# Last attention tile by plain stores in halves; routed gate and up with mid features in rows

## Chip, cores and metric

The kernel runs on the 8 NeuronCores of one Trainium2 chip. Each core computes one of the 8 sequences of the batch (4096 tokens of 1024 features) and talks to no other core. The metric is the device time of the slowest core in microseconds (us).

## What is computed

One transformer block with attention and a mixture of experts side by side, both on the same normalised rows, and the residual:

```python
xn = _layernorm(x)                       # x: (8, 4096, 1024) float32
x = x + attn(xn) + ffn(xn)

# attn: one head of 1024 features, no mask
xq, xk, xv = xn @ wq.T, xn @ wk.T, xn @ wv.T
xq, xk = rotary(xq), rotary(xk)
attn = softmax(xq @ xk.T / sqrt(1024)) @ xv @ wo.T

# ffn: 2 shared experts (mid 512), 16 routed experts (mid 256), top 2 of 16
out = sum_n (silu(x @ wg_s[n]) * (x @ wu_s[n])) @ wd_s[n]
w = top2(softmax(x @ router_w)), divided by the sum of the two
h = silu(x @ wg_r[e]) * (x @ wu_r[e]) * w[e]
out = out + sum_e h @ wd_r[e]
```

## The kernel before

Matmul inputs are bf16, sums are float32 in the eight banks of PSUM. The program has three stages that follow each other on every engine: the shared experts, layer norm, router and fused weights wv wo (until about 415 us of the profile); the projections with rotary (until about 765 us); and attention together with the routed experts. The change touches the last stage only.

**The attention loop.** `NSTEP` = 265 steps, `n = 0..264`; tile `i = n // 8` is 128 queries, `s = n % 8` a block of 512 keys. In a step TensorE does the scores of block s (8 matmuls over 512 columns into bank 2 or 3, L856), `weigh(n - 9)`: the product of probabilities and values for the block of nine steps earlier (8 matmuls into banks 4 and 5, L826), and `turn(n - 8)`: four transposes of probabilities (L837), which VectorE copies to `pt` (L994). In the last nine steps there are no scores left. At the first step of a tile VectorE combines the finished tile of two before: `ob = pall[banks 4, 5] * rl + ob` (L984), where `ob` was loaded with the residual x. GpSimd adds `ob` to `out` with an accumulating DMA (L1068); `out` already holds the shared experts' part.

**The routed tiles.** The token slots are grouped by expert in `NRT` = 79 tiles of 128 rows, gathered by GpSimd with indirect DMAs: rows `xg`, gate and up weights `wgu`, down weights `wdb`. `stage(n)` gives each tile t three steps (`what` = 0, 1, 2), from step 6 on, and tile t's down matmuls run in the stages 0 and 1 of tile t+1:

- what 0: first half of the down matmuls of tile t-1 (L874, bank 7), then eight transposes of `xg` (L881, bank 6), which ScalarE copies to `xgt` (L941).
- what 1: gate and up together: 8 matmuls with `xgt` as the loaded operand and 512 columns of `wgu` moving (L892, bank 7); tokens lie in the 128 rows and the 256 + 256 mid features in the columns. Then the second half of the down matmuls of t-1 (L900, bank 6). ScalarE takes the tanh of the gate half (L947), VectorE makes `ta = (tanh + 1) * gate` (L997) and `hh = ta * combine weight * up` (L1002), the weight being one number per row (`w_of`).
- what 2: two transposes of `hh` (L909, bank 6), copied by VectorE to `ht` (L1009), since the down matmuls need the mid features in rows.

ScalarE copies the down results from PSUM to `yb` (L936, L950), and GpSimd adds them to `out` by rows with an accumulating indirect DMA (L1081). All accumulating DMAs, those of `ob` and of `yb`, follow one another: each waits for the landing of the one before (`s_acc`, in the order of the list `added`; `y_done` and `o_done` give a DMA's place in it).

**Order.** Each engine's instructions are written out by step; semaphores join them. SyncE's queue in this stage holds the loads of the next queries (L1098) and of the residual rows into `ob` (L1101), in the order of the tiles. At the end of the block each engine drains and all meet (recorded under L164).

Of the kernel before, what the change touches and what calls it, by code (L numbers as in the profile page):

```python
# [18 lines left out]
S = 4096  # L19
# [66 lines left out]
def build():  # L86
# [572 lines left out]
    def phase_pa(over):  # L659
# [133 lines left out]
        hh = ar.take("a_h", MID_R, BF16)  # L793
        ht = ar.take("a_ht", MID_R, BF16)
# [12 lines left out]
        s_r3, s_r3e, s_y, s_ye = sem(root, "a_r3"), sem(root, "a_r3e"), sem(root, "a_y_"), sem(root, "a_ye")  # L807
        s_own2 = sem(root, "a_own")
        B0 = 6
# [6 lines left out]
        def tensor_a(pe):  # L816
            def weigh(k):
# [5 lines left out]
                for kc in range(4):  # L823
                    for h in range(2):
                        o = (4 * (k % 8) + kc) * 1024 + h * 512
                        mm = pe.matmul(bank(4 + h), pt[k % 3][:, kc * 128:kc * 128 + 128],  # L826
                                       xv[:, o:o + 512],
                                       start=(k % 8 == 0 and kc == 0), stop=(k % 8 == 7 and kc == 3))
# [12 lines left out]
            for n in range(NSTEP):  # L841
# [26 lines left out]
                if what == 0 and 0 <= t <= NRT:  # L868
                    if t >= 1:

                        pe.wait_ge(s_r3e, t)
                        pe.wait_ge(s_wd[(t - 1) % 2], 16 * ((t - 1) // 2 + 1))
                        for m in range(2):
                            mm = pe.matmul(bank(7), ht[:, m * 128:m * 128 + 128],  # L874
                                           wdb[(t - 1) % 2][:, m * D:m * D + 512],
                                           start=(m == 0), stop=(m == 1))
                        mm.then_inc(s_y, 1)
                    if t < NRT:
                        pe.wait_ge(s_xg[t % 2], 16 * (t // 2 + 1))
                        for c in range(NCH):  # L880
# [4 lines left out]
                elif what == 1 and 0 <= t <= NRT:  # L885
                    if t < NRT:
# [4 lines left out]
                        for c in range(NCH):  # L891
                            mm = pe.matmul(bank(7), xgt[:, c * 128:c * 128 + 128],  # L892
                                           wgu[t % 2][:, c * 512:(c + 1) * 512],
                                           start=(c == 0), stop=(c == NCH - 1))
                        mm.then_inc(s_r2, 1)
                    if t >= 1:
                        if t < NRT:
                            pe.wait_ge(s_r1e, t + 1)
                        for m in range(2):
                            mm = pe.matmul(bank(6), ht[:, m * 128:m * 128 + 128],  # L900
# [3 lines left out]
                elif what == 2 and 0 <= t < NRT:  # L904
                    pe.wait_ge(s_h, t + 1)
                    if t >= 1:
                        pe.wait_ge(s_ye, 2 * t)
                    for m in range(2):
# [309 lines left out]
```

## Time and profile before

| | us |
|---|---|
| timed runs | 1971.61, 2320.22, 2348.59 (median 2320.22) |
| the profiled execution: its time | 1965.29 |
| its span on the slowest core (core 6) | 1963.6 |
| spans of the eight cores | 1948.0 to 1963.6 |
| TensorE busy | 1900.6 (97%) |
| VectorE, ScalarE, GpSimd busy | 847.9 (43%), 502.3 (26%), 519.1 (26%) |

The profile is of one execution on its slowest core. PE is TensorE's matmuls, PEld its weight loads, DVE VectorE, ACT ScalarE, POOL GpSimd, SP SyncE; a q behind the name is the engine's queue of instructions that aren't counted as busy. Starts are us from the start of the span. Matmuls are pipelined, so a group's duration reaches over the start of the next one. Some matmul records are missing, so a group of 8 can show 7 or fewer.

### The profile page before, as it was taken

What the parts mean: (1) busy time and instruction counts of PE and PEld (TensorE: products, weight loads), DVE (VectorE), ACT (ScalarE), POOL (GpSimd) and SP (SyncE); (2) the same over time, 40 slices, a digit from 0 to 9 for tenths busy, and PEclk for the clock granted to TensorE, in tenths of its full rate; (3) what the DMA queues carried; (4) which work ended last, traced back from release to release, by engine and by line L of the source; (5) the groups of instructions that cost most, each with busy time, mean ns of one, the idle gap of its engine ahead of it and who ended that gap; (6) DMA issues with size and microseconds to landing.
All of it is one profiled execution on the core that took longest, in us unless ns stands there. A gap on an engine that the chain in (4) does not pass through costs nothing.

```text
span 1963.6 us, 30948 instructions; the slowest of 8 cores (1948.0 to 1963.6 us)
## 1 busy us (share of the span) xinstructions
PE 1900.6 (97%) x10270; PEld 925.2 (47%) x10474; DVE 847.9 (43%) x1779; ACT 502.3 (26%) x812; POOL 519.1 (26%) x541
## 2 busy tenths in 40 slices
PE   4999999999999999999999999999999999999997
PEld 2444444444444444444545454454545454544543
DVE  3434444547777775333333333333333333333332
ACT  4333223211111112223223222322322332232220
POOL 3111001012222101333333333333333333333310
PEclk9999999999999999999999999999999999999999
DMA  9779536544334336767767876788878686675442
GB/s 185 151 180 196 153 97 135 118 131 113 93 101 108 97 99 139 125 124 138 141 126 134 160 137 128 136 160 144 153 137 150 119 160 130 118 149 101 77 70 44
DMA packets 143080, 253.14 MB, mean 129 GB/s; under 512 B 79280, under 2 KB 79568, under 8 KB 138800
## 3 DMA queue, kind: packets, MB, share of 16 engines
q0 software_dynamic: 55472, 145.04, 44.7%
q1 hardware_dynamic: 87456, 106.12, 19.0%
q8 instruction: 90, 1.47, 0.3%
q14 instruction: 62, 0.51, 0.1%
HBM read 367.08 MB, written 92.68 MB: 234 GB/s over the span
## 4 chain that ended last, share of the span: by engine, by line
PE 76%; DMA 12%; DVE 7%; issue 2%; SPq 1%; POOL 0%; ACT 0%; DVEq 0%; ACTq 0%; POOLq 0%
PE pall L826 22%; PE pall L856 21%; DMA q_rows<-p_qst 8%; PE pall L892 7%; PE pall L303 6%; PE pall L320 6%; PE pall L307 5%; PE pall L837 3%; DVE p_rot L746 2%; DVE p_rot L742 2%; PE pall L881 2%; PE pall L900 2%; PE pall L874 2%; PE pall L287 1%; DVE p_qst L744 1%
## 5 line engine op out<-in xcount | busy, mean ns | idle before, releaser
L826 PE MATMUL pall<-xvS,a_pt 128*128 128x512 bf16 x2011 | 479.2, 379 | 4.4 <-DVE a_pt L994 1.9
L965 DVE TENSOR_SCALAR_CACHE_REDUCE a_sc<-pall 128x512 f32<-128x512 f32 x256 | 177.0, 692 | 337.3 <-PE pall L856 282.9
L826 PEld LDWEIGHTS pall<-xvS,a_pt 128*128 128x128 bf16 x2048 | 199.3, 98 | 244.7 <-issue 7.3
L856 PE MATMUL pall<-kallS,a_q 128*128 128x512 bf16 x998 | 239.2, 381 | 1.3
L856 PE MATMUL pall<-kallS,q_first 128*128 128x512 bf16 x1000 | 237.5, 380 | 1.9 <-DVE a_sc L965 0.7
L994 DVE COPY a_pt<-pall 128x512 bf16<-128x512 bf16 x256 | 108.4, 424 | 255.4 <-PE pall L837 255.4
L1081 POOL DMA_INDIRECT out<-a_y,tablS x79 | 127.9, 1619 | 149.8 <-DMA out<-a_o 70.3
L936 ACT COPY a_y<-pall 128x512 f32<-128x512 f32 x79 | 46.2, 585 | 467.3 <-PE pall L874 373.4
L921 ACT ACTIVATE a_pr<-a_sc,smallS 128x1024 bf16<-128x1024 f32 x128 | 145.9, 1143 | 60.2 <-DVE smallS L971 60.2
L892 PE MATMUL pall<-a_wgu,a_xgt 128*128 128x512 bf16 x601 | 145.6, 381 | 4.8 <-DMA a_wgu<-wgu,widxS 3.3
L1031 POOL DMA_INDIRECT a_xg<-xn_rows,tablS x79 | 78.1, 988 | 258.7 <-PE pall L881 149.6
L856 PEld LDWEIGHTS pall<-kallS,q_first 128*128 128x128 bf16 x1024 | 96.7, 98 | 102.9 <-issue 1.2
L856 PEld LDWEIGHTS pall<-kallS,a_q 128*128 128x128 bf16 x1024 | 96.9, 98 | 101.2 <-issue 2.1
L1036 POOL DMA_INDIRECT a_wgu<-wgu,widxS x79 | 79.4, 1005 | 234.6 <-PE pall L892 216.8
L303 PE MATMUL pall<-xvS,s_wg 128*128 128x512 bf16 x493 | 121.2, 386 | 6.9 <-ACT xvS L362 5.3
L307 PE MATMUL pall<-xvS,s_wu 128*128 128x512 bf16 x504 | 120.4, 379 | 0.4
L701 PE MATMUL pall<-xvS,wqS 128*128 128x512 bf16 x503 | 116.8, 383 | 3.8 <-DVE kallS L748 3.4
L320 PE MATMUL pall<-s_wd,s_hs 128*128 128x512 bf16 x502 | 115.9, 384 | 3.1 <-ACT s_dst L378 2.4
L678 PE MATMUL pall<-wvoS,xvS 128*128 128x512 bf16 x500 | 114.8, 380 | 0.6
L701 PE MATMUL pall<-xvS,wkS 128*128 128x512 bf16 x502 | 114.9, 379 | 0.5
L742 DVE TENSOR_TENSOR p_rot<-pall,p_tab 128x1024 f32<-128x1024 f32 x64 | 78.4, 1225 | 85.2 <-DMA q_rows<-p_qst 62.4
L754 POOL DMA_INDIRECT slots<-recS,sidxS x64 | 64.0, 1000 | 193.5 <-PE pall L701 188.6
(128 smaller groups left out, 1910.0 us busy)
## 6 DMA issues: line engine op xcount, KB each, us to landing
p_tab<-tab SPq DMA_DIRECT2D x32, 768.0 KB, 5.0
s_x<-x SPq DMA_DIRECT2D x32, 512.0 KB, 7.8
out<-s_dst SPq DMA_DIRECT2D x64, 256.0 KB, 4.6
a_o<-x SPq DMA_DIRECT2D x32, 512.0 KB, 4.5
out<-a_o POOLq DMA_DIRECT2D x32, 512.0 KB, 6.1
xn_rows<-s_xr SPq DMA_DIRECT2D x32, 256.0 KB, 5.8
q_rows<-p_qst SPq DMA_DIRECT2D x64, 128.0 KB, 4.8
q_first<-q_rows SPq DMA_DIRECT2D x16, 256.0 KB, 3.6
```

Of the source, the lines that this page charges most:

```text
L303: mm = pe.matmul(bank(b), wg[:, m * 1024 + c * 128:m * 1024 + c * 128 + 128], xnt(tt, c), start=(c == 0), stop=(c == NCH - 1))
L307: mm = pe.matmul(bank(b + 1), wu[:, m * 1024 + c * 128:m * 1024 + c * 128 + 128], xnt(tt, c), start=(c == 0), stop=(c == NCH - 1))
L320: mm = pe.matmul(bank(6 + h), hs[tt % 2][:, m * 512 + j * 128:m * 512 + j * 128 + 128], wd[:, m * 1024 + h * 512:m * 1024 + h * 512 + 512] ...
L678: mm = pe.matmul(bank(4 + h), xnt(tt, d)[:, c * 128:c * 128 + 128], wvo[:, d * D + h * 512:d * D + h * 512 + 512], start=(d == 0), stop=(d ...
L701: mm = pe.matmul(bank(pairs[u % 3][half]), w[:, d * D + col:d * D + col + 128], xnt(tt, d), start=(d == 0), stop=(d == NCH - 1))
L742: own.step(dve.tensor_mul(rot[:, :], pall[:, b:b + 1024], tb[:, 0:1024]))
L826: mm = pe.matmul(bank(4 + h), pt[k % 3][:, kc * 128:kc * 128 + 128], xv[:, o:o + 512], start=(k % 8 == 0 and kc == 0), stop=(k % 8 == 7 an ...
L856: mm = pe.matmul(bank(2 + n % 2), qb[i % 2][:, c * 128:c * 128 + 128], kall[:, o:o + 512], start=(c == 0), stop=(c == NCH - 1))
L892: mm = pe.matmul(bank(7), xgt[:, c * 128:c * 128 + 128], wgu[t % 2][:, c * 512:(c + 1) * 512], start=(c == 0), stop=(c == NCH - 1))
L921: act.activation(pr[:, k * 1024:(k + 1) * 1024], sc[:, k * 1024:(k + 1) * 1024], AF.Exp, bias=nmx[i % 2], accum_out=lp[i % 2][:, k:k + 1]) ...
L965: dve.tensor_scalar(sc[:, s * 512:(s + 1) * 512], bank(2 + n % 2), SCALE, None, ALU.mult, ALU.max, accum_out=mx[:, s:s + 1]).then_inc(s_se, 1)
L1081: gp.indirect_dma_start(out_d, bass.IndirectOffsetOnAxis(ap=row_of[:, t - 1, 0:1], axis=0), yb[(t - 1) % 2][:, :], None, compute_op=ALU.ad ...
```

## The change

**Routed tiles.** Gate and up are computed the other way round: a chunk of 128 mid features of `wgu` is the loaded operand and `xgt` (128 tokens) moves, for 4 chunks of mid features times 8 chunks of the hidden dimension, 32 matmuls over 128 columns. Bank 7 then has the mid features in its rows: gate in columns 0 to 255, up in 256 to 511, two chunks each. The product goes straight to `ht`, now two buffers, and the transposes of `hh`, their copy and stage 2 are gone. The combine weight, which is per token, is applied by ScalarE when it takes the down results out of PSUM (`sums`, an Identity activation with a scale per row). The waits that ran over the transposes are replaced: TensorE's first down matmuls wait for the product (`s_h`), and the transposes of `xg` for tile t (bank 6) wait until the second down half of tile t-2 has been copied.

**The last attention tile.** Its residual isn't loaded into `ob`, and it isn't among the accumulating DMAs. When the last accumulation of routed rows has landed, SyncE loads the 128 rows of `out` and of x into `yb[0]` and `yb[1]`, and VectorE adds them at step 261. The last `weigh` runs its matmuls in the order of the halves (4 for bank 4, then 4 for bank 5), VectorE combines each half when it is ready into `yb[0]`, SyncE stores each half plainly, and waits for both to land.

```diff
@@ -790,8 +790,8 @@
         ta = ar.take("a_t", MID_R, F32)
-        hh = ar.take("a_h", MID_R, BF16)
-        ht = ar.take("a_ht", MID_R, BF16)
+        ht = [ar.take("a_ht%d" % i, MID_R, BF16) for i in range(2)]
         ys = Area(XV + 8 * 8192, REG)
@@ -804,8 +804,11 @@
         s_r1, s_r1e, s_r2, s_th, s_h = sem(root, "a_r1"), sem(root, "a_r1e"), sem(root, "a_r2"), sem(root, "a_th"), sem(root, "a_h_")
-        s_r3, s_r3e, s_y, s_ye = sem(root, "a_r3"), sem(root, "a_r3e"), sem(root, "a_y_"), sem(root, "a_ye")
+        s_y, s_ye = sem(root, "a_y_"), sem(root, "a_ye")
         s_own2 = sem(root, "a_own")
+        s_base, s_sum, s_half = sem(root, "a_base"), sem(root, "a_sum"), sem(root, "a_half")
+        s_fin, s_last = sem(root, "a_fin"), sem(root, "a_last")
         B0 = 6
@@ -820,12 +823,16 @@
                     pe.wait_ge(s_oe, k // 8)
-                for kc in range(4):
-                    for h in range(2):
-                        o = (4 * (k % 8) + kc) * 1024 + h * 512
-                        mm = pe.matmul(bank(4 + h), pt[k % 3][:, kc * 128:kc * 128 + 128],
-                                       xv[:, o:o + 512],
-                                       start=(k % 8 == 0 and kc == 0), stop=(k % 8 == 7 and kc == 3))
+                order = [(kc, h) for kc in range(4) for h in range(2)]
+                if k == 8 * NTOK - 1:
+                    order.sort(key=lambda p: p[1])
+                for kc, h in order:
+                    o = (4 * (k % 8) + kc) * 1024 + h * 512
+                    mm = pe.matmul(bank(4 + h), pt[k % 3][:, kc * 128:kc * 128 + 128], xv[:, o:o + 512],
+                                   start=(k % 8 == 0 and kc == 0), stop=(k % 8 == 7 and kc == 3))
+                    if k == 8 * NTOK - 1 and (kc, h) == (3, 0):
+                        mm.then_inc(s_half, 1)
                 mm.then_inc(s_av, 1)
@@ -868,15 +875,17 @@
-                        pe.wait_ge(s_r3e, t)
+                        pe.wait_ge(s_h, t)
                         pe.wait_ge(s_wd[(t - 1) % 2], 16 * ((t - 1) // 2 + 1))
                         for m in range(2):
-                            mm = pe.matmul(bank(7), ht[:, m * 128:m * 128 + 128],
+                            mm = pe.matmul(bank(7), ht[(t - 1) % 2][:, m * 128:m * 128 + 128],
                                            wdb[(t - 1) % 2][:, m * D:m * D + 512],
                                            start=(m == 0), stop=(m == 1))
                         mm.then_inc(s_y, 1)
                     if t < NRT:
                         pe.wait_ge(s_xg[t % 2], 16 * (t // 2 + 1))
+                        if t >= 2:
+                            pe.wait_ge(s_ye, 2 * (t - 1))
                         for c in range(NCH):
@@ -888,29 +897,33 @@
                             pe.wait_ge(s_ye, 2 * t - 1)
-                        for c in range(NCH):
-                            mm = pe.matmul(bank(7), xgt[:, c * 128:c * 128 + 128],
-                                           wgu[t % 2][:, c * 512:(c + 1) * 512],
-                                           start=(c == 0), stop=(c == NCH - 1))
+                        for m in range(4):
+                            for c in range(NCH):
+                                o = c * 512 + m * 128
+                                mm = pe.matmul(bank(7)[:, m * 128:m * 128 + 128], wgu[t % 2][:, o:o + 128],
+                                               xgt[:, c * 128:c * 128 + 128],
+                                               start=(c == 0), stop=(c == NCH - 1))
                         mm.then_inc(s_r2, 1)
                     if t >= 1:
                         if t < NRT:
                             pe.wait_ge(s_r1e, t + 1)
+                        elif t >= 2:
+                            pe.wait_ge(s_ye, 2 * (t - 1))
                         for m in range(2):
-                            mm = pe.matmul(bank(6), ht[:, m * 128:m * 128 + 128],
+                            mm = pe.matmul(bank(6), ht[(t - 1) % 2][:, m * 128:m * 128 + 128],
                                            wdb[(t - 1) % 2][:, m * D + 512:m * D + 1024],
                                            start=(m == 0), stop=(m == 1))
                         mm.then_inc(s_y, 1)
-                elif what == 2 and 0 <= t < NRT:
-                    pe.wait_ge(s_h, t + 1)
-                    if t >= 1:
-                        pe.wait_ge(s_ye, 2 * t)
-                    for m in range(2):
-                        mm = pe.matmul(bank16(6)[:, m * 128:m * 128 + 128], hh[:, m * 128:m * 128 + 128],
-                                       ident, start=True, stop=True, is_transpose=True)
-                    mm.then_inc(s_r3, 1)
         def scalar_a(act):
+            w_of = tabl[:, :].rearrange("p (t c) -> p t c", c=2)
+            def sums(t, h, b):
+                act.activation(yb[t % 2][:, h * 512:h * 512 + 512], bank(b), AF.Identity,
+                               scale=w_of[:, t, 1:2].bitcast(F32)).then_inc(s_ye, 1)
             def expo(i, k):
@@ -933,7 +946,7 @@
                             act.wait_ge(s_acc, 16 * y_done(t - 3))
-                        act.copy(yb[(t - 1) % 2][:, 0:512], bank(7)).then_inc(s_ye, 1)
+                        sums(t - 1, 0, 7)
                     if t < NRT:
@@ -947,14 +960,13 @@
                         act.wait_ge(s_y, 2 * t)
-                        act.copy(yb[(t - 1) % 2][:, 512:1024], bank(6)).then_inc(s_ye, 1)
+                        sums(t - 1, 1, 6)
                 if s == 7 and i < NTOK:
                     expo(i, 0)
                     expo(i, 1)
         def vector_a(dve):
             own = Chain(dve, s_own2)
-            w_of = tabl[:, :].rearrange("p (t c) -> p t c", c=2)
             for n in range(NSTEP):
@@ -976,11 +988,25 @@
                     dve.reciprocal(rl[(i - 1) % 2], rl[(i - 1) % 2]).then_inc(s_rl, 1)
+                if n == 8 * NTOK + 5:
+                    dve.wait_ge(s_base, 32)
+                    dve.tensor_add(yb[1][:, :], yb[1][:, :], yb[0][:, :]).then_inc(s_sum, 1)
                 if s == 0 and i >= 2:
                     a = i - 2
+                    dve.wait_ge(s_rl, a + 1)
+                    if a == NTOK - 1:
+                        dve.wait_ge(s_sum, 1)
+                        for h in range(2):
+                            if h == 0:
+                                dve.wait_ge(s_half, 1)
+                            else:
+                                dve.wait_ge(s_av, 8 * NTOK)
+                            dve.scalar_tensor_tensor(yb[0][:, h * 512:h * 512 + 512], bank(4 + h), rl[a % 2],
+                                                     yb[1][:, h * 512:h * 512 + 512], ALU.mult, ALU.add
+                                                     ).then_inc(s_fin, 1)
+                        continue
                     dve.wait_ge(s_av, 8 * a + 8)
                     dve.wait_ge(s_x, 16 * (a + 1))
-                    dve.wait_ge(s_rl, a + 1)
                     dve.scalar_tensor_tensor(ob[:, :], pall[:, 4 * 512:6 * 512], rl[a % 2], ob[:, :],
@@ -996,24 +1022,17 @@
                                                       ALU.add, ALU.mult))
-                    if t >= 1:
-                        dve.wait_ge(s_r3, t)
+                    if t >= 2:
+                        dve.wait_ge(s_y, 2 * (t - 1))
                     own.hold()
-                    dve.scalar_tensor_tensor(hh[:, :], ta[:, :], w_of[:, t, 1:2].bitcast(F32),
-                                             bank(7)[:, MID_R:2 * MID_R], ALU.mult, ALU.mult
-                                             ).then_inc(s_h, 1)
-                elif what == 2 and 0 <= t < NRT:
-                    dve.wait_ge(s_r3, t + 1)
-                    if t >= 1:
-                        dve.wait_ge(s_y, 2 * t)
-                    dve.tensor_copy(ht[:, :], bank16(6)[:, 0:MID_R]).then_inc(s_r3e, 1)
+                    dve.tensor_mul(ht[t % 2][:, :], ta[:, :], bank(7)[:, MID_R:2 * MID_R]).then_inc(s_h, 1)
         added = []
         for n in range(NSTEP):
             t, what = stage(n)
-            if n % 8 == 0 and n >= 16:
+            if n % 8 == 0 and 16 <= n < 8 * NTOK + 8:
                 added.append(("O", n // 8 - 2))
...
@@ -1096,9 +1115,19 @@
                     sp.dma_start(qb[i % 2][:, :], q_d[i + 2]).then_inc(s_q[i % 2], 16)
-                if i >= 1:
+                if 1 <= i < NTOK - 1:
                     sp.wait_ge(s_acc, 16 * o_done(i - 1))
                     sp.dma_start(ob[:, :], x_d[i * 128:i * 128 + 128, :]).then_inc(s_x, 16)
+            r = S - 128
+            sp.wait_ge(s_acc, 16 * y_done(NRT - 1))
+            sp.dma_start(yb[0][:, :], out_d[r:r + 128, :]).then_inc(s_base, 16)
+            sp.dma_start(yb[1][:, :], x_d[r:r + 128, :]).then_inc(s_base, 16)
+            for h in range(2):
+                sp.wait_ge(s_fin, h + 1)
+                sp.dma_start(out_d[r:r + 128, h * 512:h * 512 + 512], yb[0][:, h * 512:h * 512 + 512]
+                             ).then_inc(s_last, 16)
+            sp.wait_ge(s_last, 32)
```

## Rows read from the trace of the kernel before

**Rows 1.** The page: busy us of the engines; shares of the chain that ended last.

```profile
PE 1900.6 (97%) x10270; PEld 925.2 (47%) x10474; DVE 847.9 (43%) x1779; ACT 502.3 (26%) x812; POOL 519.1 (26%) x541
PE 76%; DMA 12%; DVE 7%; issue 2%; SPq 1%; POOL 0%; ACT 0%; DVEq 0%; ACTq 0%; POOLq 0%
```

**Rows 2.** Stretches: busy us of each engine (instructions), granted clock, DMA share, GB/s.

```profile
core 6: us, PE busy (x) PEld busy (x) DVE busy (x) ACT busy (x) POOL busy (x), PEclk, DMA share, GB/s
800.00:1800.00 1000.00, 993.22 (x5656) 498.90 (x5768) 357.51 (x951) 295.80 (x498) 353.68 (x309) 1.00 0.75 138
...
1900.00:1950.00 50.00, 46.71 (x263) 23.15 (x266) 16.44 (x43) 9.27 (x16) 1.80 (x2) 1.00 0.21 43
```

**Rows 3.** TensorE's timeline, 1870 to 1884.5: start us, duration us, engine line operation.

```profile
1873.77 0.61 PE L881 MATMUL pall<-squaresS,a_xg 128*128 128x128 bf16 x8
1874.22 1.89 PE L856 MATMUL pall<-kallS,q_first 128*128 128x512 bf16 x8
...
1877.90 1.89 PE L892 MATMUL pall<-a_wgu,a_xgt 128*128 128x512 bf16 x8
1879.62 0.60 PE L900 MATMUL pall<-a_wd,a_ht 128*128 128x512 bf16 x2
...
1883.73 0.28 PE L909 MATMUL pall<-squaresS,a_h 128*128 128x128 bf16 x2
1883.84 1.03 PE L856 MATMUL pall<-kallS,q_first 128*128 128x512 bf16 x4
```

**Rows 4.** Groups by line: count | busy us, mean ns | idle us before.

```profile
L337 PE MATMUL pall<-s_abf,squaresS 128*128 128x16 bf16 x32 | 1.0, 170 | 0.0
```

**Rows 5.** Line L337: weight loads, ns min/median/max, first and last start.

```profile
L337 PEld LDWEIGHTS pall<-s_abf,squaresS x32: 95/96/97, 375.3 to 376.1; 128*128 128x128 bf16 x32
```

**Rows 6.** Groups by line on ScalarE and VectorE, whole span.

```profile
L354 ACT ACTIVATE s_xr<-s_x,smallS 128x1024 bf16<-128x1024 f32 x32 | 39.6, 1240 | 140.6 <-POOL smallS L565 140.6
L343 ACT ACT_TABLE_LOAD x1 | 1.3, 1283 | 6.3 <-DMA squaresS<-squares 6.3
L744 DVE TENSOR_TENSOR p_qst<-p_rot 128x512 bf16<-128x512 f32 x32 | 22.2, 692 | 3.3
L530 DVE SCALAR_TENSOR_TENSOR s_th<-s_th,pall 128x512 f32<-128x512 f32 x64 | 44.0, 687 | 157.9 <-ACT s_th L370 157.2 <-DVE s_ra L409 0.3 <-DVE s_e L459 0.2
```

**Rows 7.** Timeline, 1206 to 1211: the copy of xgt and the gate/up after it.

```profile
1206.69 1.02 ACT L941 COPY a_xgt<-pall 128x1024 bf16<-128x1024 bf16 x1
...
1210.24 1.03 PE L892 MATMUL pall<-a_wgu,a_xgt 128*128 128x512 bf16 x4
```

**Rows 8.** Timelines of the end: SyncE's load, VectorE, TensorE's last matmuls, GpSimd's DMA.

```profile
1914.55 0.33 SPq L1101 DMA_DIRECT2D a_o<-x  x1
...
1944.38 0.42 DVE L994 COPY a_pt<-pall 128x512 bf16<-128x512 bf16 x1 [1.00 <-PE pall L837]
1946.33 0.42 DVE L994 COPY a_pt<-pall 128x512 bf16<-128x512 bf16 x1 [1.52 <-PE pall L837]
...
1949.89 3.62 PE L826 MATMUL pall<-xvS,a_pt 128*128 128x512 bf16 x15
...
1953.75 1.28 DVE L984 SCALAR_TENSOR_TENSOR a_o<-pall,smallS,a_o 128x1024 f32<-128x1024 f32 x1 [3.10 <-PE pall L826]
1955.64 0.88 POOL L1068 DMA_DIRECT2D out<-a_o  x1 [16.55 <-DVE a_o L984]
```

**Rows 9.** Line L164, the closing drains: duration ns min/median/max, start us.

```profile
L164 SPq DRAIN  x1: 138/138/138, 1944.3 to 1944.3; - x1
...
L164 POOLq DRAIN  x1: 2355/2355/2355, 1961.0 to 1961.0; - x1
```

**Rows 10.** DMA issues from 1950 on: count, size, us from issue to landing.

```profile
out<-a_o POOLq DMA_DIRECT2D x1, 512.0 KB, 5.3
```

**Rows 11.** DMA issues of 1800 to 1964: a 256 KB load on SyncE's queue.

```profile
a_q<-q_rows SPq DMA_DIRECT2D x1, 256.0 KB, 2.6
```

**Rows 12.** Line L648, the 64 stores of s_dst into out in the first stage.

```profile
L648 SPq DMA_DIRECT2D out<-s_dst x64: 332/338/1372, 106.5 to 415.1; - x64
...
DMA to landing us min/median/max: 2.0/4.6/8.7
```

More of the change, by code:

```diff
@@ L1062, in gpsimd_a @@
                 t, what = stage(n)
-                if n % 8 == 0 and n >= 16:
+                if n % 8 == 0 and 16 <= n < 8 * NTOK + 8:
                     i = n // 8 - 2
```

## Prediction

> **What bounds the kernel now.** I read the page first for the share of each engine and the chain of waits: TensorE is busy 97% of the span and carries 76% of the chain that ended last; the rest of that chain is mostly in the stage ahead of attention [rows 1]. The table of stretches shows it for the part that the change touches: between 800 and 1800 us TensorE is busy 993.22 of 1000 us at granted clock 1.00, which is the upper of its two levels, 2.4 GHz, while VectorE has 36% and ScalarE 30% [rows 2]. So in the loop a microsecond of TensorE's own work is a microsecond of the span, and work taken from VectorE or ScalarE is worth nothing. The loop ends with attention alone (the last routed tile is issued at step 244 of 265), and then there is a tail in which nothing covers anything: last matmul, VectorE's combination, the accumulating store, its landing, and the closing of the engines [rows 8, 9, 10]. The two halves of the change sit in these two places, so I cost them apart.
>
> **Part 1, the routed tiles (79 of them).** The timeline of TensorE has whole groups with all their records. Since matmuls overlap, the cost of a group is the distance from its start to the start of the next one, not its own duration.
>
> - Gate/up before: 1877.90 to 1879.62, 1.72 us for 8 matmuls of 512 columns, 215 ns each [rows 3].
> - The transposes of `xg` are pairs of the kind that the new gate/up has, one weight load and one matmul over 128 columns: 1873.77 to 1874.22, 0.45 us for 8, 56 ns each [rows 3].
> - The two transposes of `hh`, which go: 1883.73 to 1883.84, 0.11 us [rows 3].
>
> The new gate/up has the same 4096 columns in 32 pairs: 32 x 56 ns = 1.79 us, 0.07 us more per tile, and 79 x 0.07 = +5.5 us. The removed transposes give 79 x 0.11 = -8.7 us. Net -3.2 us. The rows have a grain of 10 ns in 0.45 us, so this sum is good to about 3 us.
>
> The price of a pair in a series of 32 isn't shown by any row, so I bound it. From below: the ranking step has 32 pairs in series, each with a weight load of its own, over 16 columns; all 32 take 1.0 us with no idle time [rows 4], and the 32 weight loads start between 375.3 and 376.1 us [rows 5], 25 to 30 ns apart. So the supply of instructions and of weights holds at 32 in a row at more than twice the rate that is needed, and these matmuls also accumulate into the same 16 columns one after the other, so neither does accumulation onto fresh results hold them up. From above: a weight load has a duration of 96 to 98 ns [rows 5], and if it were not hidden a pair would take 98 ns. The nearest row by shape is the 56 ns of the transposes, and the ranking step says that length of the series doesn't matter; I take 56. Trainium skill, "TensorE: Matmul & The Clock Gate", section "Back-to-back issue gap", speaks against this change: in a sustained stream of weight load and matmul it gives about 81 ns for 128 columns, and calls the 56 ns that of an isolated gap. By it the gate/up would be 2.59 us and the sum would gain 69 us instead of 5.5. The traces here don't follow it over 8 pairs; it stands among the rivals.
>
> What else moves in the loop costs nothing while covered:
>
> - The combine weight moves from VectorE's product to the two copies of `ys` on ScalarE, now an Identity activation with a scale. An Identity with scale and bias already runs in this kernel, 1024 columns in 1240 ns [rows 6], so 512 should stay near 0.6 us, and the whole span has one table load although Tanh, Identity and Exp alternate [rows 6]. Behind it on ScalarE is the copy of `xgt`, which TensorE's gate/up needs: it ended at 1207.71 and gate/up began at 1210.24 [rows 7]. 2.5 us of cover per tile; gone, each microsecond is 79 us.
> - VectorE loses the copy of `ht`. Cover irrelevant: not on the path.
> - New waits on TensorE: the transposes of tile t wait for the second copy of tile t-2, which ScalarE does right after its matmuls two steps (some 8 us) earlier; the first down matmuls wait for the product, done one to two steps earlier. What queues behind them is the whole next score group, so a miss would be visible at once as idle time of TensorE; I cost it at 0.
> - 24 more pairs per tile less 2 mean 44 x 79 = 3476 more TensorE instructions; the 32-pair series above excludes their supply as a limit.
>
> **Part 2, the tail.** Before: 15 recorded of 16 matmuls from 1949.89 for 3.62 us end at 1953.51; VectorE starts 0.24 us later, after three waits, for 1.28 us; GpSimd starts its DMA at 1955.64 [rows 8]; it lands 5.3 us on, at 1960.94 [rows 10]; then GpSimd's drain runs 2.355 us from 1961.0 [rows 9], and the span ends at 1963.6.
>
> After: the four matmuls of the first half are done 4 x 0.216 us before 1953.51, at 1952.65, so its combination (a 128x512 one of this kind is 687 ns [rows 6]) runs beside the other four. The second half starts at about 1953.6 and ends at 1954.3. SyncE issues the store about 0.15 us later, 1954.45. A 256 KB transfer of SyncE's queue lands after 2.6 us when the DMAs are quiet [rows 11], and stores of this very form (256 KB from 128x512 into `out`) after 2.0 to 8.7, median 4.6, in the loaded first stage [rows 12]. The first half went 0.85 us ahead on the same engines, so I take 2.9: landed at 1957.35. SyncE's drain is 0.14 us [rows 9], the closing handshake some 0.15: end at 1957.6. GpSimd's own long drain no longer follows the last landing: its last wait is now for the store of tile 30, issued at 1938.21 before, so the drain is over by about 1946. Gain 6.0 us: 0.75 on VectorE, 0.45 on the issue, 2.4 on the landing, 2.4 on the drain. Bounds: 4.3 with the median landing of 4.6, 6.9 with 2.0.
>
> The new work of the tail is covered. The two loads of the base come in SyncE's order behind the load issued at 1914.55 [rows 8], so they land near 1920, 25 us before VectorE adds them at step 261. The add over 128x1024 f32 is two of the 692 ns kind [rows 6], at most 1.4 us; it falls between the copies at 1944.38 (0.42 us) and 1946.33, a gap of 1.53 us [rows 8]. Beyond that gap stands another 1.1 us or so, as the matmuls that use the copy start a step after the transposes. The chip does 1 MB more of reads there at a DMA share of 0.21 [rows 2].
>
> **Sum.** -3.2 - 6.0 = -9.2 us. The profiled execution took 1965.3 us (span 1963.6 and 1.7 around it): 1956.1. Of the three timed runs shown one (1971.6) lies 0.3% above the profiled one; the median, 2320.2, lies 18% above it, and nothing in the profiled rows shows what stretched it. The forecast is for an execution like the profiled one; the 0.5% is what it says of any other.
>
> **Rivals.**
>
> - *The weight load sets the pace of short matmuls* (slower). Where loads can't run ahead of 128-column matmuls for long, each pair costs the 98 ns of a load: 32 x 0.098 = 3.14 us, +1.42 x 79 = +112 us, and 1965.3 + 112 - 8.7 - 6.0 = 2063. The kernel breaks even at a pair of 60 ns ((1720 + 110 + 6000/79)/32) and is 2% slower from 75 ns. For it: 98 ns as the duration of every load. Against: 8 pairs at 56 ns, 32 at under 30 ns. Chance 0.06. By the 81 ns of the Trainium skill (TensorE: Matmul & The Clock Gate, Back-to-back issue gap) it would be 1965.3 + 69 - 8.7 - 6.0 = 2020.
> - *The tail is given back to the stores.* The two halves share their engines, and a landing is decided by the write's completion, not by who issued it. If the second takes 5.3 us as the old one, 3.6 of the 6.0 us remain, and 1958.5; if the longest, 8.7, 0.2 remains, and 1961.9. Against: DMAs are quiet there. Chance 0.08.
> - *A new wait in the loop.* ScalarE's scaled copies, or the transposes' wait for them, cost TensorE 0.2 us per tile: +16 us, 1972. Against: the 2.5 us of cover. Chance 0.04.
>
> **How the numbers follow.** My forecast, a small gain of 4 to 15 us, has 0.82. 2% (39 us) is about what a measurement of this kernel can tell from no change; forecast and the last two rivals lie inside it, the first rival above it, and no case reaches a gain of 2%. So 0.92 the same, 0.06 slower, 0.02 faster for what I haven't seen. The range: lowest if 32 pairs cost no more than 8 long matmuls (-8.7) and the tail gives 6.9: 1949.7, less a microsecond for a DMA's luck; highest if a pair takes 60 ns (+0.20 x 79 = +15.8) with the tail at 4.3: 1968.1.
>
> **What would show it.** The gate/up group's length from its start to the next start: 1.79 us right, 3.1 the first rival. The period of three steps shorter by 0.04 us. TensorE's busy share between 800 and 1800 still over 99%. The last VectorE combination of 0.69 us starting 0.1 us after the last matmul; 2.6 to 3.3 us from the last SyncE DMA to its landing; GpSimd's drain ending near 1946. The prediction is wrong if TensorE idles ahead of the transposes, the down matmuls or gate/up, if ScalarE shows more than one table load, or if the chain of waits at the end still runs over GpSimd.

## The result and the profile after

| | before | changed |
|---|---|---|
| profiled execution, us | 1965.29 | 1960.70 |
| span of its slowest core | 1963.6 (core 6) | 1958.3 (core 4) |
| ratio of the times, first comparison | | 0.9962 (0.9945 to 0.9979) |
| ratio, the same kernel run again | | 0.9945 (0.9921 to 0.9969) |

The medians (1995.19 us before and 1964.78 after over five runs each; 2320.22 before over the three shown ahead of the prediction) hold executions in which the cores of one die or of both ran at a lower clock; the ratios leave these out. The change makes the kernel 0.4 to 0.55% faster, which a limit of 2% calls the same. Forecast: 1956.1 and 0.9953.

The page of the changed kernel, busy us and the new gate/up and copies (count | busy us, mean ns | idle before):

```profile
PE 1894.7 (97%) x11977; PEld 994.9 (51%) x12212; DVE 828.7 (42%) x1702; ACT 517.5 (26%) x812; POOL 518.5 (26%) x540
...
L924 ACT ACTIVATE a_y<-pall,tablS 128x512 f32<-128x512 f32 x158 | 108.5, 687 | 455.7 <-PE pall L881 357.7
...
L904 PE MATMUL pall<-a_xgt,a_wgu 128*128 128x128 bf16 x2528 | 155.7, 221 | 3.2 <-DMA a_wgu<-wgu,widxS 3.2
```

The scaled copies take 687 ns; the plain ones took 585. TensorE's timeline of the changed kernel, start and duration in us, beside [rows 3]:

```profile
1861.41 0.61 PE L890 MATMUL pall<-squaresS,a_xg 128*128 128x128 bf16 x8
...
1875.54 0.61 PE L890 MATMUL pall<-squaresS,a_xg 128*128 128x128 bf16 x8
...
1879.66 1.95 PE L904 MATMUL pall<-a_xgt,a_wgu 128*128 128x128 bf16 x32
1881.66 0.38 PE L914 MATMUL pall<-a_wd,a_ht 128*128 128x512 bf16 x1
1881.88 1.89 PE L863 MATMUL pall<-kallS,q_first 128*128 128x512 bf16 x8
```

All 32 matmuls are recorded. Of the two behind them the first isn't, so they begin one matmul of 0.216 us ahead of 1881.66, at about 1881.45: 1.79 us for the 32, the forecast's figure. Core 5 has both on record, 1.78 us from start to start:

```profile
1675.99 1.95 PE L904 MATMUL pall<-a_xgt,a_wgu 128*128 128x128 bf16 x32
1677.77 0.59 PE L914 MATMUL pall<-a_wd,a_ht 128*128 128x512 bf16 x2
```

Gate/up with the second down half goes from 2.16 us (1877.90 in [rows 3] to 1880.06) to 2.22. The start of the next group before:

```profile
1880.06 1.89 PE L856 MATMUL pall<-kallS,q_first 128*128 128x512 bf16 x8
```

Three steps take 14.13 us (1861.41 to 1875.54); the median over the loop, on every core, is 14.127 us against 14.178 before. That is 0.051 us per tile, 4.0 us over the loop.

The end, on timelines and on the line of the closing drains; it answers to [rows 8, 9]:

```profile
1945.97 0.42 DVE L1020 COPY a_pt<-pall 128x512 bf16<-128x512 bf16 x1 [1.19 <-PE pall L844]
1946.31 1.22 DVE L993 TENSOR_TENSOR a_y<-a_y,a_y 128x1024 f32<-128x1024 f32 x1
...
1947.92 0.42 DVE L1020 COPY a_pt<-pall 128x512 bf16<-128x512 bf16 x1 [0.39 <-PE pall L844]
...
1951.48 3.62 PE L832 MATMUL pall<-xvS,a_pt 128*128 128x512 bf16 x16
...
1954.34 1.62 DVE L1004 SCALAR_TENSOR_TENSOR a_y<-pall,smallS,a_y 128x512 f32<-128x512 f32 x2 [2.10 <-PE pall L832]
1955.17 1.21 SPq L1128 DMA_DIRECT2D out<-a_y  x2
```

```profile
L164 POOLq DRAIN  x1: 2273/2273/2273, 1945.2 to 1945.2; - x1
...
L164 SPq DRAIN  x1: 7/7/7, 1958.1 to 1958.1; - x1
```

```profile
out<-a_y SPq DMA_DIRECT2D x2, 256.0 KB, 2.0
```

The last matmul ends at 1955.10 and the span at 1958.3: 3.2 us, where it was 1953.51 to 1963.6, 10.1 us. The tail gives 6.9 us. The sum of the loads is added in the gap between two copies, as forecast, with 0.39 us left.

**Where the rest went.** The two slowest cores compared: the tail -6.9, the last 20 steps (from step 245 on) -0.1, the attention loop up to step 245 -2.6 (1140.8 to 1138.2), and +4.4 before attention, whose first weight loads are at 751.0 and 755.4. Outside the span the two executions spent 1.7 and 2.4 us, another +0.7.

```profile
L856 PEld LDWEIGHTS pall<-kallS,q_first x1024: 95/98/98, 751.0 to 1900.7; 128*128 128x128 bf16 x171
```

```profile
L863 PEld LDWEIGHTS pall<-kallS,q_first x1024: 95/98/98, 755.4 to 1902.4; 128*128 128x128 bf16 x171
```

No instruction ahead of attention was changed, and over all cores and traces of this study its start lies between 741.8 and 758.2 us. But on the mean of eight cores the loop (start of step 9 to start of step 244) gained only 0.3 us, 1113.6 to 1113.3, where the steady period gives 4.0. The waits of TensorE in the loop show a part of the reason. Core 5, before and changed, us in total, times, longest:

```profile
PE pall L874 <- DMA a_wd<-wdr,widxS: 0.3, 1, 0.3
```

```profile
PE pall L881 <- DMA a_wd<-wdr,widxS: 6.6, 4, 4.0
```

TensorE waits for down weights that land late. Over eight cores it is 6.2 us before and 20.6 us changed. GpSimd's timeline ahead of the longest of these waits (core 5, changed) shows how they come about:

```profile
1631.80 1.60 POOL L1100 DMA_INDIRECT out<-a_y,tablS  x1 [0.30 <-issue]
1633.67 1.02 POOL L1060 DMA_INDIRECT a_wd<-wdr,widxS  x1 [0.27 <-issue]
1646.52 0.97 POOL L1087 DMA_DIRECT2D out<-a_o  x1 [11.83 <-DMA out<-a_y,tablS]
...
1654.82 1.63 POOL L1100 DMA_INDIRECT out<-a_y,tablS  x1 [4.74 <-DMA out<-a_o]
1656.71 1.03 POOL L1060 DMA_INDIRECT a_wd<-wdr,widxS  x1 [0.27 <-issue]
```

The accumulation issued at 1631.80 lands at about 1646. The next two wait for it in turn, and the load of the down weights stands behind the second in GpSimd's queue. It was issued at 1656.71 and TensorE got it at 1669.7, 4.1 us later than it would have gone on. That load was also slow on its own, 13 us where the median on this core is 8.7. And the stall costs more than itself. Stretches of the same core:

```profile
1667.00:1670.00 3.00, 0.25 (x2) 0.16 (x3) 0.00 (x0) 0.00 (x0) 2.45 (x2) 1.00 0.57 90
1670.00:1674.00 4.00, 4.00 (x18) 1.69 (x17) 0.00 (x0) 1.59 (x2) 1.17 (x2) 0.58 0.97 156
1674.00:1680.00 6.00, 6.00 (x56) 3.86 (x55) 2.13 (x6) 1.91 (x3) 1.00 (x1) 1.00 0.55 150
```

After the idle time the granted clock is 0.58 on average for 4 us, mostly the lower level of 1.2 GHz, and another 1.7 us are lost.

### The profile page after: what moved, and what is told of

It reads as the page before. It is cut to its first block, busy times and chain, and to the rows that moved or that the text cites. A ratio compares the mean times of both kernels' runs of the same rounds, so it can differ in the third digit from the quotient of the medians.

```text
span 1958.3 us, 34084 instructions; the slowest of 8 cores (1943.8 to 1958.3 us)
## 1 busy us (share of the span) xinstructions
PE 1894.7 (97%) x11977; PEld 994.9 (51%) x12212; DVE 828.7 (42%) x1702; ACT 517.5 (26%) x812; POOL 518.5 (26%) x540
## 4 chain that ended last, share of the span: by engine, by line
PE 76%; DMA 12%; DVE 7%; issue 2%; SPq 1%; ACT 0%; POOL 0%; DVEq 0%; POOLq 0%; ACTq 0%
PE pall L832 22%; PE pall L863 21%; DMA q_rows<-p_qst 7%; PE pall L904 7%; PE pall L303 5%; PE pall L320 5%; PE pall L307 5%; PE pall L844 3%; DVE p_rot L746 2%; DVE p_rot L742 2%; PE pall L890 2%; PE pall L881 2%; PE pall L914 1%; PE pall L287 1%; DMA xvS<-s_xr 1%
## 5 line engine op out<-in xcount | busy, mean ns | idle before, releaser
L863 PE MATMUL pall<-kallS,q_first 128*128 128x512 bf16 x984 | 232.8, 379 | 3.0 <-DVE a_sc L977 0.9
L863 PE MATMUL pall<-kallS,a_q 128*128 128x512 bf16 x980 | 233.1, 379 | 2.3
L924 ACT ACTIVATE a_y<-pall,tablS 128x512 f32<-128x512 f32 x158 | 108.5, 687 | 455.7 <-PE pall L881 357.7
L904 PE MATMUL pall<-a_xgt,a_wgu 128*128 128x128 bf16 x2528 | 155.7, 221 | 3.2 <-DMA a_wgu<-wgu,widxS 3.2
L904 PEld LDWEIGHTS pall<-a_xgt,a_wgu 128*128 128x128 bf16 x2528 | 146.0, 98 | 3.7 <-issue 3.7
L717 ACT CAST xvS<-pall 128x512 bf16<-128x512 f32 x64 | 37.5, 585 | 299.4 <-PE pall L678 299.4
```

What stands on the lines that cost most here:

```text
L863: mm = pe.matmul(bank(2 + n % 2), qb[i % 2][:, c * 128:c * 128 + 128], kall[:, o:o + 512], start=(c == 0), stop=(c == NCH - 1))
L904: mm = pe.matmul(bank(7)[:, m * 128:m * 128 + 128], wgu[t % 2][:, o:o + 128], xgt[:, c * 128:c * 128 + 128], start=(c == 0), stop=(c == NC ...
L924: act.activation(yb[t % 2][:, h * 512:h * 512 + 512], bank(b), AF.Identity, scale=w_of[:, t, 1:2].bitcast(F32)).then_inc(s_ye, 1)
```

## The experiments

**One part at a time, and the changed kernel again.** Two theories on the loop: A, the waits for down weights come by chance and the routed part is worth its shorter period; B, the routed part makes them more frequent. `e1_routed_only` is the changed kernel with the old tail, `e2_tail_only` the kernel before with the new tail (the diffs are those hunks of the change). The expectations count the tail from the start of the last matmul, 0.38 us earlier than the tables here. By stalls they mean each step's time above its usual one, summed over the loop, on the mean of the cores, whatever its cause; 3.7 and 7.3 us are the first traces of the two kernels.

> The routed part of the change alone; the last attention tile leaves as before. Theory A (the gain of the whole change comes from the tail; the routed part is worth its shorter steady period, but late DMAs on GpSimd's queue stall TensorE as often as chance has it): median period of three steps 14.13 us against 14.18, so up to 4 us less in the loop, seen only on cores without a stall; the end from the last matmul to the span's end stays at 10.5 to 10.9 us; timed ratio 0.997 to 1.000. Rival B (the routed part causes new stalls, since ScalarE's scaled copies are longer and hold the accumulations back): stalls summed over the loop about 7 us per core against 3.7, in this kernel as in the changed one, and a ratio of 1.000 or above.

> The new tail alone; gate and up as before. Theory A: from the last matmul to the span's end 3.6 to 3.8 us instead of 10.5 to 10.9, so 7.0 us less, ratio 0.9965; stalls in the loop like those of the kernel before, at either theory. If A holds, the changed kernel is at most 4 us faster than this one; if B holds, the changed kernel is no faster than this one.

> The changed kernel again, for a second trace of the loop on eight cores. Theory A: the sum of stalls per core varies from trace to trace by as much as the two first traces differ (3.7 and 7.3 us on average over the cores) and isn't always above that of the kernel before. Rival B: again 7 us or more on average. Tail 3.6 to 3.8 us in either case. Start of attention within 742 to 755 us, as in both first traces, since nothing before it is changed.

| | ratio to before | tail, us | loop, mean of 8 cores | TensorE waiting for a_wd, sum of 8 cores |
|---|---|---|---|---|
| before | 1 | 10.1 | 1113.6 | 6.2 |
| changed | 0.9962 | 3.2 | 1113.3 | 20.6 |
| changed again | 0.9945 (0.9921 to 0.9969) | 3.2 | 1111.7 | 14.6 |
| routed part only | 0.9978 (0.9959 to 0.9998) | 10.1 | 1110.4 | 5.4 |
| tail only | 0.9955 (0.9930 to 0.9979) | 3.2 | 1113.8 | 8.5 |

In the traces the tail is the larger part, 7 us. The times say the same less sharply: 0.45% (8.8 us) for the tail alone, 0.22% (4.3 us) for the routed part alone, 0.38% and 0.55% (7.5 and 10.8 us) for both. The intervals overlap, so the times don't separate the changed kernel from the tail alone. The loop of one and the same kernel varies by 1.6 us from trace to trace, and the waits for weights with it. So the first trace of the changed kernel was one of its worse ones. In the expectations' measure the stalls are about 4.6 us with the routed part only, 5.9 in the second trace of the changed kernel and 3.9 with the tail only: rival B's 7 us came in neither of the new traces with the routed part, but both lie above the 3.7 of the kernel before. Whether B is false these three don't tell.

**The weights' load ahead of the accumulation.** `e4_down_first`:

```diff
                     if t + 2 < NRT:
                         gp.wait_ge(s_r2, t + 1)
                         gate_up(t + 2)
+                    if t + 1 < NRT:
+                        if t >= 1:
+                            gp.wait_ge(s_y, 2 * t)
+                        down(t + 1)
                     if t >= 1:
                         gp.wait_ge(s_ye, 2 * t)
...
-                    if t + 1 < NRT:
-                        if t >= 1:
-                            gp.wait_ge(s_y, 2 * t)
-                        down(t + 1)
```

> The changed kernel with the load of the next down weights issued on GpSimd's queue ahead of the accumulating DMA of the same stage instead of behind it. Theory A (the stalls ahead of the first down matmuls are weights that come late because GpSimd waits in order for the landing of an accumulation before it issues their load): no wait of TensorE for a_wd any more, the sum of stalls per core falls from 7 us to about 3 or less, 2 to 5 us faster than the changed kernel. Rival C (the loads are late because the DMA engines are busy, not because they are issued late): stalls stay as they are.

On none of the eight cores does TensorE wait for a_wd any more; the loop is 1109.9 us on the mean, the lowest but one of the study and 3.4 below the changed kernel's first trace. The timed ratio is 0.9945 (0.9922 to 0.9968), equal to that of the changed kernel beside it, so the 2 to 5 us that were expected don't show in the times; in the loop it is 1.8 us against the second trace and 3.4 against the first. Rival C falls: issued earlier, the loads are in time. The stalls of every cause fall to about 4.1 us a core, not to 3. Two cores still wait in all 1.6 and 4.7 us for VectorE's copy of the probabilities.

**The same on the kernel before, and a second trace of it.**

> The kernel before with only the load of the next down weights moved ahead of the accumulating DMA. If late down weights are a trait of GpSimd's order in both kernels, TensorE no longer waits for a_wd here either, and this gains what the kernel before loses to them: 6.2 us summed over eight cores, so under 1 us per core and nothing that the timed ratio can show (0.998 to 1.001). The period stays at 14.18 us.

> The kernel before again, for a second trace of it. Theory A (waits for the down weights come as chance has it): their sum over eight cores can be as large as in the kernels with the routed change, 5 to 21 us. Rival B (the routed change makes them more frequent): again 6 to 9 us as in the two traces with the old routed part, below the mean of 12 of those with the new one, and none of over 1 us at step 21, where the new ones have two to four cores each.

With the earlier load the kernel before has no wait for a_wd either, the ratio is 1.0019 (0.9998 to 1.0041), so no gain, and the loop 1112.7 us. Against the 1109.9 us of `e4_down_first` this is the routed change with the waits for down weights gone on both sides: 2.8 us of the 4.0 that the period gives. The second trace of the kernel before has 4.4 us of these waits, its loop 1113.7 us, and no core with a stall of over 1 us at step 21. Kernels with the routed change and GpSimd's old order, by trace (without the one with doubled gate/up, whose steps are longer and which has none of these waits): 5.4, 9.2, 11.4, 12.6, 14.6 and 20.6 us, and at step 21 one to four cores of eight with over 1 us in each; with the old routed part: 4.4, 6.2, 8.5 and, below, 4.9 us, and at step 21 no core with over 1 us. So B holds in part: the waits are a trait of both kernels, and they are more frequent with the change. The sums of the two groups overlap (5.4 us with the change, 8.5 without it); what happens at step 21 parts all ten traces.

**Are the longer copies to blame?** `e8_plain_copy` puts the plain copies into the changed kernel (the combine weights are left out), `e12_before_scaled_copies` the scaled ones into the kernel before (the weights are applied twice):

```diff
-                act.activation(yb[t % 2][:, h * 512:h * 512 + 512], bank(b), AF.Identity,
-                               scale=w_of[:, t, 1:2].bitcast(F32)).then_inc(s_ye, 1)
+                act.copy(yb[t % 2][:, h * 512:h * 512 + 512], bank(b)).then_inc(s_ye, 1)
```

> The changed kernel with ScalarE's two scaled activations replaced by the plain copies of before; the combine weights are left out of the result. Theory A: the copies take 585 ns instead of 687, and nothing else moves, period 14.13 us, stalls within the spread of the other traces. Rival B: stalls fall to those of the kernel before, since it was the longer copies that delayed the accumulations.

> The kernel before with ScalarE's two copies of the down results replaced by the scaled activations of the changed kernel; the combine weights are then applied twice. It takes apart rival B: the accumulations, and the weights' load behind them on GpSimd's queue, can be later because the copies are 0.1 us longer. Expected under B: waits of TensorE for a_wd at step 21 on two to four cores, sum 10 us or more. Under A, or if something else of the routed change delays them: the sum and the steps of the kernel before. Period 14.18 us in both.

No, as far as one trace of each can tell. The changed kernel with plain copies (585 ns again) still has 9.2 us of waits and a core with 2.0 us at step 21; the kernel before with the scaled ones has 4.9 us and no core with over 1 us there. In both executions two neighbouring cores were much slower than the rest (see the last section); they hold 2.4 of the 9.2 us and none of the 4.9. What else in the routed part brings the waits is left open.

**Does the pace of 128-column pairs hold?** `e9_pairs_twice`:

```diff
-                        for m in range(4):
+                        for m in (0, 1, 2, 3, 0, 1, 2, 3):
```

> The changed kernel with the 32 matmuls of gate and up computed twice per tile (64 pairs of weight load and 128-column matmul in a row; the result is the same). By the 56 ns of the traces the period of three steps grows by 32 x 56 ns = 1.79 us to 15.91 us and the span by 79 x 1.79 = 141 us, to about 2100. By the 98 ns of a weight load, or the 81 ns that the Trainium skill (TensorE: Matmul & The Clock Gate, Back-to-back issue gap) gives for a sustained stream, the added 32 would cost 3.1 or 2.6 us a tile and the span would be above 2160.

TensorE's timeline on core 0:

```profile
1504.19 3.74 PE L904 MATMUL pall<-a_xgt,a_wgu 128*128 128x128 bf16 x64
1507.76 0.59 PE L914 MATMUL pall<-a_wd,a_ht 128*128 128x512 bf16 x2
```

64 pairs take 1507.76 - 1504.19 = 3.57 us, 55.8 ns each, and the period is 15.914 us, 1.787 more than 14.127. Six cores end between 2084.1 and 2095.0 us, cores 5 and 4 at 2124 and 2132. The 98 ns of a weight load aren't seen as a pace. Nor are the 81 ns that the Trainium skill gives for 128 columns in a sustained stream (TensorE: Matmul & The Clock Gate, Back-to-back issue gap); its formula for the isolated gap at the full clock, N/2.4 + 2.5 ns, gives 55.8 for 128 columns, and the traces agree with that.

**What the tail is made of.** `e6_pool_stores` issues the two stores from GpSimd:

```diff
-                sp.wait_ge(s_fin, h + 1)
-                sp.dma_start(out_d[r:r + 128, h * 512:h * 512 + 512], yb[0][:, h * 512:h * 512 + 512]
+                gp.wait_ge(s_fin, h + 1)
+                gp.dma_start(out_d[r:r + 128, h * 512:h * 512 + 512], yb[0][:, h * 512:h * 512 + 512]
...
```

> The changed kernel with its last two plain stores issued by GpSimd instead of SyncE; halves, sums and the rest as they are. It tells whether the tail's gain is due to the plain store as such or to the queue. Theory D (half of the gain is GpSimd's closing drain, which again follows the last landing, and its slower issue): from the last matmul to the end about 6.5 to 7.5 us, against 3.6 with SyncE and 10.1 before. Rival E (the accumulation costs the time, the queue doesn't matter): about 4 us.

`e7_whole_store` combines and stores the tile in one piece:

```diff
-                        for h in range(2):
...
+                        dve.scalar_tensor_tensor(yb[0][:, :], pall[:, 4 * 512:6 * 512], rl[a % 2],
+                                                 yb[1][:, :], ALU.mult, ALU.add).then_inc(s_fin, 1)
...
+            sp.dma_start(out_d[r:r + 128, :], yb[0][:, :]).then_inc(s_last, 16)
```

> The changed kernel with the last tile combined in one instruction and stored with one DMA of 512 KB on SyncE. Expected by the rows: combination 1.28 us instead of 0.81, landing 3.0 to 3.5 us instead of 2.1, so 1.5 to 1.9 us more from the last matmul to the end than with halves. If the halves bring nothing, the same 3.6 us.

The stores from GpSimd (timeline, and the drain of the same trace):

```profile
1955.11 0.56 POOL L1111 DMA_DIRECT2D out<-a_y  x1 [0.28 <-issue]
```

```profile
L164 POOLq DRAIN  x1: 2437/2437/2437, 1957.6 to 1957.6; - x1
```

6.6 us from the last matmul (1953.68) to the end (1960.3): theory D. Of the tail's 6.9 us, 3.4 are those of the queue: 2.4 for the drain, 0.5 for the issue (the second store starts 1.43 us after the last matmul, on SyncE 0.94), 0.4 for the landing (2.4 us against 2.0). The other 3.5 are a store that starts 0.7 us earlier than before and lands in 2.4 us instead of 5.3, a plain write of half the size in place of the accumulation. In one piece it takes 4.4 us (1950.20 to 1954.6; landing 2.6 us for 512 KB), so the halves are worth 1.2 us, less than the 1.5 to 1.9 expected, as the large store landed faster than I had thought. It also says what the landing's 5.3 us were: of the 3.3 that went, 2.7 are the accumulation and GpSimd's queue together, 0.6 the half size.

**A version with both gains.** `e5_best` is `e4_down_first` with the last tile but one combined in halves behind the copy of the probabilities:

```diff
-                if k == 8 * NTOK - 1:
+                if k in (8 * NTOK - 9, 8 * NTOK - 1):
...
+                if n == 8 * NTOK:
+                    k = n - 8
+                    dve.wait_ge(s_t, k + 1)
+                    dve.wait_ge(s_av, k - 2)
+                    dve.tensor_copy(pt[k % 3][:, :], bank16(k % 2)[:, 0:512]).then_inc(s_te, 1)
...
+                    if a == NTOK - 2:
+                        dve.wait_ge(s_x, 16 * (a + 1))
+                        for h in range(2):
...
```

> The changed kernel with two additions: the down weights' load ahead of the accumulating DMA (as in the earlier run), and the last tile but one combined in halves on VectorE, behind the copy of the probabilities instead of ahead of it, with its last product in the order of the halves. Theory A: TensorE's wait for that copy near the end (2.05 us in the trace of the changed kernel) falls to about 0.8, so 1.2 us less in the last 21 steps, on top of the 2 to 5 us of the earlier load; ratio to the kernel before about 0.993. Rival: the wait is only moved to the next step, the last 21 steps stay at 61.2 us.

TensorE's wait there, in the changed kernel and in this one:

```profile
1940.00 1.67 PE L832 MATMUL pall<-xvS,a_pt 128*128 128x512 bf16 x7 [2.05 <-DVE a_pt L1020]
```

```profile
1934.95 1.89 PE L832 MATMUL pall<-xvS,a_pt 128*128 128x512 bf16 x8 [0.78 <-DVE a_o L1009]
```

From step 245 to the start of the last matmul it takes 60.1 us instead of 61.2 (within 0.1 on every core), the loop is 1109.1 us, the lowest of the study, and no core waits for a_wd. By the traces that is 3.7 to 5.3 us better than the two traces of the changed kernel (1.1 there, 2.6 and 4.2 in the loop). The times don't show it: the ratio is 0.9952 (0.9932 to 0.9972) where about 0.993 was expected, beside 0.9962 and 0.9945 of the changed kernel; the profiled execution took 1955.08 us.

## Why the prediction was right or wrong

- **Pace of the short pairs, +5.5 us: right.** 1.79 us for 32, as worked out from eight transposes, and 55.8 ns each also over 64. The first rival, given 0.06, is refuted.
- **Steady gain of the routed tiles, -3.2 us: right in kind, 0.8 us too small.** The period gives 0.051 us a tile (0.060 more for gate/up, 0.111 less for the transposes), 4.0 us. The prediction had 0.07 for gate/up and said that its rows left some 3 us open.
- **New waits in the loop costed at 0: wrong, and it is the step of the mechanism that failed.** I looked at the waits that the change writes down (the second copy of t-2, the product) and at ScalarE's copy, and none of them stalls TensorE in the traces of the changed kernel. What stalls it is a load at the end of GpSimd's in-order queue behind an accumulation, which I didn't price, though the kernel before already waited 6.2 us for it over its cores. With the change it is 5.4 to 20.6 us. Two traces of the old loop and the tail-only one have a mean of 1113.7 us, five of the new (changed twice, routed only, both tail variants) 1111.6: 2.1 us of the 4.0 arrive, and in the first trace 0.3. The waits for down weights are not all of that loss: they went from 6.4 us over the cores to 12.9 on the mean of these traces, 0.8 us a core of the 1.9 missing, and a fallen clock behind some of them adds to it; with them gone from both kernels 2.8 us of the 4.0 arrive. The rest isn't assigned. One of the prediction's own signs of being wrong, TensorE idle ahead of the down matmuls, is there; the kernel before has it too, which the prediction didn't look for. The third rival had a stall (0.04), but in the wrong place.
- **The scaled copy "near 0.6 us": 0.687 us,** 0.1 longer than the plain one, and as covered as I said.
- **Tail -6.0 us: right in mechanism, 0.9 us too small.** The landing of the second half took 2.0 us, not 2.9, which was the lower bound that the first stage's stores had shown; SyncE's drain 0.007 us, not 0.14; against it each half's combination took 0.75 us, not 0.69. The drain of GpSimd ended at 1947.5, so its 2.4 us went as worked out. The second rival didn't happen; that it doesn't matter who issues the store, as it says, is not so here: 2.0 us to the landing from SyncE, 2.4 from GpSimd.
- **The time, 1956.1 us: the profiled execution took 1960.7,** a gain of 4.6 us where 9.2 were forecast. 4.4 us of the difference are the later start of attention on the slowest core. The sum has this at nothing without a reason, and it moves by 16 us between cores and executions: for this pair of executions it is the largest error. The time outside the span adds 0.7, taken as 1.7 us and found to be 2.4; the loop and the last steps gave 2.7 instead of 3.2, and the tail 0.9 more. Over repeated runs the gain is 7.5 us (0.9962) and 10.8 us (0.9945) of 1965, on both sides of the 9.2, and the stretches that the change touches add up to 9.1 (2.1 in the loop, 0.1 in the last steps, 6.9 in the tail). That this is so near the forecast is luck: the period gave 0.8 us more, 1.9 of that gain got lost in the loop, and the tail gave 0.9 more. The class, the same within 2%, had 0.92.

## What to carry over

In a loop that one engine fills, price an edit by that engine's distance from start to start, and then look for what in-order queue feeds it: a prefetch that stands behind a wait for an accumulation is only as early as that landing, and one load moved ahead of it took all of those waits away, though the times don't show the 2 us or so that this is worth. At the end of a program, look at which engine has to close last: half of this tail's gain came from letting GpSimd finish early and SyncE issue the last store. And a gain of half a per cent needs the stretch it is in, cut out of several traces; one execution's slowest core has more chance in it than that.

## What the runs showed of the hardware

- GpSimd's closing drain takes 2.27 to 2.44 us in every trace, SyncE's 0.007 to 0.14 us. With the same stores issued by GpSimd instead of SyncE (`e6_pool_stores`) it followed the last landing and made up 2.4 of the 3.4 us more.
- An idle time of 4.1 us on TensorE was followed by 4 us at a granted clock of 0.58, so that the stall of 4.1 us cost 5.8.
- Pairs of weight load and matmul over 128 columns, each with its own 128x128 weights, run at 55.8 ns in series of 32 and of 64, though each load is recorded with 98 ns; the loads overlap the matmuls.
- In three executions of different kernels (`e8_plain_copy`, `e9_pairs_twice`, `e12_before_scaled_copies`) exactly two neighbouring cores (6 and 7, or 4 and 5) were 28 to 47 us slower than the median core of their execution, with a mean granted clock of 0.992 to 0.997. TensorE there waits for VectorE's copy of the probabilities, on core 4 of the last:

```profile
PE pall L826 <- DVE a_pt L1001: 21.5, 13, 2.8
```

The cause is open.
